# Adding an expert's output bias by a matmul instead of on VectorE, with the row weight applied in the same VectorE pass

## The diff under test

The two bias operations change engines. b2 is read as 8 rows, multiplied by 16 and split into an f16 high part (ScalarE) and a low part (GpSimd), written to a small tensor in device memory, and read back as two rows of 2048 values into partitions 0 and 1 of `b2_rows`, which now lies on the attention's weights `WT`; GpSimd sets that buffer to zero once the attention no longer needs it. For each tile TensorE multiplies a 128x128 tile of the constant 16 by the expert's 256 columns of `b2_rows` and accumulates into the high side of `ps_y`. VectorE multiplies the low side by `slot_w`, and then the high side by `slot_w` and adds the two, straight into `y_sb`. ScalarE's pass over the rows is gone, and so is the 1 MB read of b2 on SyncE's queue. TensorE waits for `y_ok` where it waited for `y_sum_ok`; both come from VectorE's second operation.

```diff
-        b2_rows = xs[:, 0:E, :].rearrange("p e d -> p (e d)")
+        b2_raw = x2[0:E, 1, :]
+        b2_hi = sb("b2_hi", [E, D], F16)
+        b2_lo = sb("b2_lo", [E, D], F16)
+        b2_wide = WT[:, :, :, :].rearrange("p a k d -> p (a k d)")
+        b2_rows = b2_wide.bitcast(F16)
+        sixteen = sb("sixteen", [P, P], F16)
...
# SyncE
+                if t == 1:
+                    sp.wait_ge(s["b2_hi_ok"], 1)
+                    sp.wait_ge(s["b2_lo_ok"], 2)
+                    sp.dma_start(b2_split[0], b2_hi[:, :]).then_inc(s["b2_split_out"], 16)
+                    sp.dma_start(b2_split[1], b2_lo[:, :]).then_inc(s["b2_split_out"], 16)
...
+            sp.wait_ge(s["b2_zeroed"], 1)
+            sp.wait_ge(s["b2_split_out"], 32)
+            sp.dma_start(b2_rows[0:2, :], b2_split.rearrange("i e n -> i (e n)")).then_inc(s["b2_rows_in"], 16)
...
-            tokens_turned(1)
-            sp.wait_ge(s["out_in"], 16 * T)
-            sp.wait_ge(s["x2_ok"], T - 1)
-            sp.wait_ge(s["x2_last"], 1)
-            sp.dma_start(b2_rows, b2.rearrange("(o e) n -> o (e n)", o=1).to_broadcast([P, E * D])).then_inc(s["b2_in"], 16)
-            for q in range(2, NT):
+            for q in range(1, NT):
                 tokens_turned(q)
...
# GpSimd
+            pool.memset(sixteen[:, :], 16.0).then_inc(s["consts"], 1)
...
+            pool.wait_ge(s["b2_hi_ok"], 1)
+            pool.tensor_scalar(b2_raw[:, :], b2_raw[:, :], 16.0, None, ALU.mult).then_inc(s["b2_lo_ok"], 1)
+            pool.wait_ge(s["b2_lo_ok"], 1)
+            pool.tensor_tensor(b2_lo[:, :], b2_raw[:, :], b2_hi[:, :], ALU.subtract).then_inc(s["b2_lo_ok"], 1)
...
+            pool.wait_ge(s["o_ps"], T)
+            pool.memset(b2_wide, 0.0).then_inc(s["b2_zeroed"], 1)
...
# ScalarE
+            act.dma_start(b2_raw, b2).then_inc(s["b2_in"], 16)
...
+            act.wait_ge(s["b2_in"], 16)
+            act.activation(b2_hi[:, :], b2_raw[:, :], ACT.Copy, scale=16.0).then_inc(s["b2_hi_ok"], 1)
...
-            def rows_scaled(t):
-
-                with filled(act, tiles, t):
-                    act.wait_ge(s["y_sum_ok"], t + 1)
-                    act.wait_ge(s["slot_w_ok"], t + 1)
-                    wait(act, "scattered", t * 16 - 48)
-                    act.activation(y_sb[t % 4], y_low[t % 2], ACT.Copy, scale=slot_w[:, at(t)]).then_inc(s["y_ok"], 1)
...
# TensorE
                 if c < FC - 1:
                     pe.matmul(sides, hi, both, start=(c == 0), stop=False)
+                    if c == 0:
+                        pe.matmul(ps_y[n][:, 0:D], sixteen[:, :], b2_of(e), start=False, stop=False)
                     mm = pe.matmul(ps_y[n][:, 0:D], lo, rhi, start=False, stop=False)
...
+            def b2_of(register):
+                return b2_bytes[:, bass.ds(pe.snap(pe.snap(register, min_val=0, max_val=E - 1) * (D * 2)), D * 2)]\
+                    .bitcast(F16)
...
-                        wait(pe, "y_sum_ok", q - 2)
+                        wait(pe, "y_ok", q - 2)
...
# VectorE, rows_out
                     dve.wait_ge(s["y_ps"], q)
-                    wait(dve, "y_ok", q - 2)
-                    if t == 0:
-                        dve.wait_ge(s["b2_in"], 16)
-                    v.scalar_tensor_tensor(out=y_low[m], in0=own, scalar=H_SCALE * W_SCALE, in1=ps_y[m][:, D:2 * D],
-                                           op0=ALU.mult, op1=ALU.add).then_inc(s["y_low_ok"], 1)
+                    dve.wait_ge(s["slot_w_ok"], q)
+                    wait(dve, "scattered", q * 16 - 64)
+                    v.tensor_scalar(y_low[m], ps_y[m][:, D:2 * D], slot_w[:, at(q - 1)], None, ALU.mult)\
+                        .then_inc(s["y_low_ok"], 1)
                     wait(dve, "y_low_ok", q)
-                    v.tensor_tensor(y_low[m], ps_y[m][:, 0:D], y_low[m], ALU.add).then_inc(s["y_sum_ok"], 1)
+                    v.scalar_tensor_tensor(out=y_sb[(k + 3) % 4], in0=ps_y[m][:, 0:D], scalar=slot_w[:, at(q - 1)],
+                                           in1=y_low[m], op0=ALU.mult, op1=ALU.add).then_inc(s["y_ok"], 1)
```

More of the change, by code:

```diff
@@ L64, in flamingo_layer @@
     XD = D + E
+    b2_split = nc.dram_tensor("b2_split", (2, E, D), F16).ap()
     xd = nc.dram_tensor("tokens_split", (N_TOK, XD), F32).ap()
@@ L269, in flamingo_layer @@
             wkvT_ps wkvT_ok0 wkvT_ok1 ctxT_ps ctxT_ok kv_ps kv_ok kv_out0 kv_out1 kv_out2 kv_out3
-            wT_ps wT_ok small_ps small_T gates_t b2_in
+            wT_ps wT_ok small_ps small_T gates_t b2_in b2_hi_ok b2_lo_ok b2_rows_in b2_split_out
             g_ctx g_ctxT_ps g_ctxT g_kv_ps g_kv g_stored
@@ L275, in flamingo_layer @@
             w_hi_ok w_lo_ok out_in
-            rt shifts_ok rt_exp comb_ok rt_ps row_ps row_ok pad_hot_ok pad_ps pad_ok span_ps span_ok from_ps from_ok prev_ok tables list_ps tile_ps tile_ok prev_ps comb_in
-            slot_w_ok gathered0 gathered1 gathered2 gathered3 xT_ps xT_ok xT_in0 xT_in1 h_ps silu_ok hhi_ok hlo_ok y_half y_ps y_low_ok y_sum_ok y_ok scattered out_done""".split()
+            rt shifts_ok rt_exp comb_ok rt_ps b2_zeroed row_ps row_ok pad_hot_ok pad_ps pad_ok span_ps span_ok from_ps from_ok prev_ok tables list_ps tile_ps tile_ok prev_ps comb_in
+            slot_w_ok gathered0 gathered1 gathered2 gathered3 xT_ps xT_ok xT_in0 xT_in1 h_ps silu_ok hhi_ok hlo_ok y_half y_ps y_low_ok y_ok scattered out_done""".split()
         s = {n: sem(n) for n in names}
@@ L474, in _ @@
             pool.memset(half[:, :], -0.5).then_inc(s["consts"], 1)
+            pool.memset(sixteen[:, :], 16.0).then_inc(s["consts"], 1)
             pool.memset(r_go[:, :, :], 1.0).then_inc(s["consts"], 1)
             pool.memset(far_ahead[:, :], -1.0).then_inc(s["consts"], 1)
-            pool.wait_ge(s["consts"], 6)
+            pool.wait_ge(s["consts"], 7)
             pool.affine_select(out=ident[:, :], in_=ident[:, :], compare_op=ALU.not_equal, fill=1.0, base=0,
@@ L486, in _ @@
                                pattern=[[1, P]], channel_multiplier=-1).then_inc(s["consts"], 1)
-            pool.wait_ge(s["consts"], 12)
+            pool.wait_ge(s["consts"], 13)
             pool.affine_select(out=far_ahead[:, :], in_=far_ahead[:, :], compare_op=ALU.not_equal, fill=4096.0, base=0,
@@ L847, in _ @@
             act.activation(xT[0].rearrange("p a c -> p (a c)"), ps_x16[:, 0:512], ACT.Copy).then_inc(s["xT_ok"], 1)
-            def rows_scaled(t):
-                with filled(act, tiles, t):
-                    act.wait_ge(s["y_sum_ok"], t + 1)
-                    act.wait_ge(s["slot_w_ok"], t + 1)
-                    wait(act, "scattered", t * 16 - 48)
-                    act.activation(y_sb[t % 4], y_low[t % 2], ACT.Copy, scale=slot_w[:, at(t)]).then_inc(s["y_ok"], 1)
             def moe(q, k, live):
-                if live(-2) and q >= FULL:
-                    rows_scaled(q - 2)
                 if live(0):
@@ L871, in moe @@
                                 .then_inc(s["silu_ok"], 1)
-                if live(-2) and q < FULL:
-                    rows_scaled(q - 2)
                 if q < UNITS - 4:
@@ L883, in _ @@
             tiles = tile_count(act)
-            expert_steps(moe, 2, 2)
+            expert_steps(moe, 2, 0)
         @block.tensor
@@ L895, in _ @@
             spin(28)
-            pe.wait_ge(s["consts"], 7)
+            pe.wait_ge(s["consts"], 8)
             pe.wait_ge(s["seg_f"], 1)
@@ L1145, in up_chunk, with down_chunk @@
                     mm.then_inc(s["h_ps"], 1)
-            def down_chunk(q, n, c, first):
+            def down_chunk(q, n, c, first, e):
                 both = weights_at(first, KC + c // 4, 0, c % 4 * D, 2 * UC).rearrange("p (a c) -> p a c", a=2)[:, :, 0:D]
@@ L1170, in first_tokens @@
                 mm.then_inc(s["xT_ps"], 1)
+            b2_bytes = b2_rows[:, :].bitcast(U8)
+            def b2_of(register):
+                return b2_bytes[:, bass.ds(pe.snap(pe.snap(register, min_val=0, max_val=E - 1) * (D * 2)), D * 2)]\
+                    .bitcast(F16)
             first_place = []
@@ L1197, in moe @@
                         .then_inc(s["prev_ps"], 1)
+                if q == 1:
+                    pe.wait_ge(s["b2_rows_in"], 16)
                 if k == 3 and q < FULL - 4:
@@ L1207, in moe @@
                         pe.wait_ge(s["hlo_ok"], q * 2)
-                        wait(pe, "y_sum_ok", q - 2)
+                        wait(pe, "y_ok", q - 2)
                         for c in range(FC):
-                            down_chunk(q - 1, n, c, first)
+                            down_chunk(q - 1, n, c, first, down)
                     if live(1):
@@ L1232, in moe @@
                         if live(-1):
-                            down_chunk(q - 1, n, c, down_first)
+                            down_chunk(q - 1, n, c, down_first, down)
                 if k == 2 and q + 2 < FULL + 4:
@@ L1246, in _ @@
             v = nc.vector
-            dve.wait_ge(s["consts"], 10)
+            dve.wait_ge(s["consts"], 11)
```

(15 more changed lines are left out.)

## The computation

```python
# after the attention: x = x + tanh(g_xattn) * attention(layernorm(x), ctx, ...)
gate_probs = softmax(x_norm @ gate_w.T)
top_v, top_i = top_k(gate_probs, 2)
comb_w = einsum('bsk,bske->bse', top_v, onehot(top_i))
for e in range(E):
    h = silu(x_norm @ w1[e] + b1[e])
    y = h @ w2[e] + b2[e]
    out = out + y * comb_w[..., e:e + 1]
x = x + tanh(g_ffn) * out
```

## The kernel as it stood

| what | value |
|---|---|
| measured time, median of 3 | 344.77 us (344.48 to 346.27) |
| the profiled execution's own time | 344.77 us |
| its span in the trace | 342.9 us |
| granted clock of TensorE, mean | 0.979 |
| busy TensorE / VectorE / ScalarE / GpSimd | 91% / 73% / 55% / 58% |
| chain that ended last, by engine | TensorE 64%, VectorE 21%, issue 5%, ScalarE 3% |
| L855, ScalarE, rows by their weight | 37 times, 509 ns each, 18.8 us |
| L1587, VectorE, b2 onto the low side | 37 times, 417 ns each, 15.4 us |
| L1590, VectorE, high side onto that (10 of them, 200 to 250 us) | 424 ns each |
| L1157, TensorE, high half of h, 512 columns | 259 times (37 tiles x 7 chunks) |

### One profiled run, no edit

The page is one execution under the profiler, slowest core; times in us unless marked ns, Lnnn a source line. Parts: engine busy times, 40 slices in busy tenths (PEclk is TensorE's granted clock), DMA queues, the critical chain, the costliest instruction groups (busy, mean ns, idle before and its releaser), DMA issues.

```text
span 342.9 us, 11216 instructions
## 1 busy us (share of the span) xinstructions
PE 312.0 (91%) x3305; PEld 253.4 (74%) x3305; DVE 250.8 (73%) x593; ACT 189.5 (55%) x526; POOL 198.6 (58%) x223
## 2 busy tenths in 40 slices
PE   7798989999998869999999999999999998999920
PEld 6457878888898658788878887878878776778710
DVE  4759999999998957868877688786886865464610
ACT  2451355665475358666767667667676655455410
POOL 2456889887764053346666666676676655663330
PEclk9899999999999999999999999999999999999985
DMA  7799999999899746245453553544545455453320
GB/s 249 235 341 417 403 419 404 414 405 387 292 381 383 259 105 161 39 76 77 67 95 56 89 88 60 93 66 79 85 68 86 79 66 95 54 94 45 35 22 10
DMA packets 51097, 58.96 MB, mean 172 GB/s; under 512 B 24424, under 2 KB 45120, under 8 KB 48864
## 3 DMA queue, kind: packets, MB, share of 16 engines
q0 software_dynamic: 9408, 26.63, 31.7%
q1 hardware_dynamic: 36320, 28.22, 26.8%
q10 hardware_dynamic: 5312, 3.37, 3.2%
HBM read 43.32 MB, written 10.16 MB: 156 GB/s over the span
## 4 chain that ended last, share of the span: by engine, by line
PE 64%; DVE 21%; issue 5%; ACT 3%; DMA 2%; POOL 2%; ACTq 0%; DVEq 0%; SPq 0%; POOLq 0%
PE ps L1143 29%; PE ps L1157 16%; PE ps L1158 8%; DVE ps L1312 5%; DVE sel L1308 2%; PE ps L1163 2%; DVE w_parts L1308 2%; PE ps L920 2%; DMA w_parts<-in_L_xattn_Wkv 2%; DVE xs L1344 1%; PE ps L1162 1%; PE ps L979 1%; DVE rden L1331 1%; DVE ps L1316 1%; PE ps L988 1%
## 5 line engine op out<-in xcount | busy, mean ns | idle before, releaser
L1143 PEld LDWEIGHTS ps<-sel,w_parts 128*128 x1776 | 120.9, 98 | 35.9 <-issue 4.0
L1143 PE MATMUL ps<-sel,w_parts 128*128 128x128 f16 x1776 | 142.1, 219 | 2.2 <-ACT sel L847 1.0
L627 POOL DMA_INDIRECT out<-sel x37 | 59.2, 1601 | 80.0 <-ACT sel L855 62.9
L869 ACT ACTIVATE sel<-ps,b1T 128x128 f32<-128x128 f32 x296 | 83.4, 368 | 29.7 <-PE ps L1143 26.2
L1157 PE MATMUL ps<-w_parts,sel 128*128 x259 | 96.0, 379 | 0.4 <-issue 0.3
L1158 PE MATMUL ps<-w_parts,sel 128*128 x259 | 70.6, 273 | 0.0
L1535 DVE SCALAR_TENSOR_TENSOR w_parts<-w_parts (+1 forms) x32 | 39.2, 1230 | 32.1 <-ACT w_parts L838 19.9
L619 POOL DMA_INDIRECT sel<-tokens_split,sel x37 | 45.1, 1219 | 16.9 <-DVE sel L1517 10.3
L1550 DVE SCALAR_TENSOR_TENSOR sel<-sel 128x512 f16<-128x512 f32 x74 | 51.2, 692 | 2.5
L1548 DVE TENSOR_SCALAR sel<-sel 128x512 f16<-128x512 f32 x74 | 31.9, 432 | 16.5 <-ACT sel L869 16.2
L855 ACT ACTIVATE sel<-xn,sel 128x256 f32<-128x256 f32 x37 | 18.8, 509 | 37.8 <-DVE xn L1590 34.1
(11 more groups left out here) (223 smaller groups left out, 423.2 us busy)
## 6 DMA issues: line engine op xcount, KB each, us to landing
w_parts<-in_L_ffn_w SPq DMA_DIRECT2D x16, 1024.0 KB
out<-xs SPq DMA_DIRECT2D x16, 128.0 KB
tokens_split<-xsplit ACTq DMA_DIRECT2D x13, 128.0 KB, 6.0
xs<-in_x ACTq DMA_DIRECT2D x2, 512.0 KB, 7.2
xs<-in_x SPq DMA_DIRECT2D x2, 512.0 KB, 6.9
near_rows<-w_parts SPq DMA_DIRECT2D x4, 256.0 KB, 6.2
xs<-in_L_ffn_b SPq DMA_DIRECT2D x1, 1024.0 KB
sel<-tokens_split,sel POOLq DMA_INDIRECT x37
```

Source lines behind the costliest of these rows:

```text
L627: pool.indirect_dma_start(out_rows, bass.IndirectOffsetOnAxis(slot_row[:, at(q - 1)], 0), y_sb[(k + 3) % 4], None, compute_op=ALU.add).the ...
L869: act.activation(h32[n][:, c * P:c * P + P], ps_h[n][:, c * P:c * P + P], ACT.Silu, bias=biases[:, c:c + 1], scale=1.0 / (X_SCALE * W_SCALE))\
L1143: mm = pe.matmul(ps_h[n][:, c * P:c * P + P], w, xx, start=(i == 0), stop=(i == len(products) - 1))
```

## Measured

The kernel now needs 1.2% more time.

The changed kernel takes 349.89 us (349.18 to 349.98, 4 runs) beside 345.5 us of the kernel before (4 runs: the three of the table above and a fourth of 346.23 us): ratio 1.0125, 95% interval 1.0098 to 1.0151. It is slower by 4.4 us. The profiled execution has a span of 347.5 us, 4.6 us more than the 342.9 us of before.

What follows compares the result with a forecast made beforehand. The prediction took the expert stage to be bound by TensorE and summed 344.77 + 4.1 (new matmuls) - 0.6 (end) + 0.2 (allowance) = 348.5 us, range 346.8 to 349.8, with chance 0.83 of slower by over 0.5%.

Steps and rivals of the forecast that it cites:

- the price of the new work: Expert stage, TensorE: one more matmul of 256 columns per tile, 0.11 us each, 37 x 0.11 = 4.1 us.
- the 4.1 us forecast: Expert stage, TensorE: 37 matmuls of 256 columns at 0.11 us each, at the clock of the rows read.
- the rest of the change: Outside the new matmul: minus 0.6 us at the kernel's end, plus 0.2 us allowance ahead of the expert stage.
- ScalarE's pass, 509 ns a tile: Expert stage: ScalarE's 509 ns per tile, removed by the change, is not on the path while TensorE is full.
- the weight load of the constant tile: TensorE, each tile: this load should hide under the 0.21 us of the matmul ahead of it.
- matmul follows matmul: Expert stage, TensorE: after three longest waits of 1.4, 1.0 and 1.0 us, two before the first tile, no gaps.
- The end: Last tile no longer passes through ScalarE between VectorE and the scatter: minus 0.52 us and its hand-over, summed as 0.6.
- VectorE's passes: Expert stage, each tile: VectorE still makes two passes of the same size and has slack.
- The allowance ahead of the stage: Ahead of the expert stage: small work on ScalarE, GpSimd and SyncE, of which 0.2 us reaches the path.
- The strongest way to the other side: Pipeline also loses three TensorE waits, 3.4 us, so not slower: 345.1 us; chance of within 0.5% 0.12.
- TensorE's three long waits: TensorE from 120 us to the end: 1.4, 1.0 and 1.0 us, two of them before the first tile.
- Giving the 1 MB read of b2 no price: Queue that brings the tokens: the read disappears, worth nothing since TensorE shows no wait for tile 2 onwards.

## Afterwards

### Why the prediction missed by a little

The forecast was 3.7 us slower (348.5 us, range 346.8 to 349.8); measured were 4.4 us slower, 349.89 us, which is 0.09 us over the range. The direction was right. Half of the 1.4 us between 348.5 and 349.89 us is the baseline: the forecast started from 344.77 us, the median of three runs, and with a fourth run it is 345.5 us. The step that failed is the price of the new work: the prediction counted its columns on the array and put the instructions that feed the array at nothing. The other half is 0.1 to 0.4 us more for the matmul and its address than the 4.1 us forecast, and 0.5 us for the rest of the change, forecast at 0.4 us less and measured at 0.1 us more; each of these is within the spread of the runs. That the 4.1 us came so near was in part luck, as the run with 16 columns below shows.

A tile's time below is the distance in the trace from the last down matmul of the tile ahead of it to its own. A fourth tile is the one that follows the register loads on TensorE's queue: two loads of four registers each, once in four tiles, with the expert and the places of the weights of those four tiles.

**Main cause of the outcome.** TensorE has no slack in the expert stage, neither in its array nor in the queue of instructions that feeds it, and the change gives it one matmul and one address instruction per tile. With both left out and all else of the change kept, the kernel took 345.39 us, 1.0003 times the kernel before. With the matmul at a constant address it took 348.1 us (1.009), with the address worked out 349.89 us (1.0125). The matmul with its address thus costs 4.2 us by the ratios and 4.5 us by the medians. ScalarE's pass, 509 ns a tile, was not on the path: taking it away brought nothing that the runs can measure.

**The columns were sized right, but they are not what the kernel pays for.** The prediction put 256 columns at 0.11 us, 37 times, 4.1 us. Every ordinary tile went from 5.28 to 5.39 us, and the weight load of the constant tile hid. But with the bias on 16 columns, which by columns should bring the kernel down to about 346.5 us, it took 349.05 us. The Trainium skill, "TensorE: Matmul & The Clock Gate", section "Wait — 56ns, not 53.3ns?", puts the distance of matmuls at full clock at their columns over 2.4 GHz plus about 2.5 ns, which as an estimate is 0.109 us for 256 columns; the trace agrees (0.11 us from the start of the new matmul to the next start). The same section has a floor of about 25 ns however few the columns; with the bias on 16 columns only the matmul took 0.03 us, which agrees.

**The missing term: instruction supply.** The prediction said that from the first tile on "matmul follows matmul" and priced the new work by its columns only. TensorE's queue also loads eight registers every four tiles, and in the kernel before this costs next to nothing (fourth tiles 5.30 to 5.46 us). With the change the same tiles take 5.73 to 5.91 us; beyond the 0.11 us that is 1.9 us over six of them. Three runs show that this is the queue and not the array: with a constant address the stage got 2.0 us shorter; with 16 columns for 256 four tiles took 21.90 us for 21.95, the array's saving coming back as a longer pause behind the load; and with two such 16-column matmuls, each with its address, the kernel took 356.38 us, more than with the full 256 columns. With the two loads set two tiles apart, the pause split and stood behind each.

The Trainium skill, "Perfetto Trace Analysis", section "Tensor Engine Instruction (MATMUL, LD_WEIGHTS)", says that TensorE's sequencer decodes an instruction, pushes it into a queue and goes on to the next while the engine works. The trace agrees and lets the lead be read: it also holds TensorE's register instructions, which the views above leave out. A tile has 38 additions that work out addresses, 0.112 us apart where nothing holds them. The change adds one instruction a tile, which takes 0.128 us of the queue. "Lead" below is the time from the start of an address instruction to the start of its matmul, at the end of the tile ahead of a register load; "hold" is the time from the start of that address instruction to the next register instruction that is not a load (0.11 us where no registers are loaded). All are means over six fourth tiles of one execution each, in us.

| bias matmul on TensorE | lead | hold | fourth tile |
|---|---|---|---|
| kernel before (none) | 1.03 | 0.90 | 5.38 |
| change without matmul and address | 0.95 | 1.05 | 5.58 |
| change, constant address | 1.13 | 1.04 | 5.51 |
| change, 16 columns | 0.62 | 1.05 | 5.99 |
| change | 0.89 | 1.07 | 5.80 |
| change, two matmuls of 16 columns | 0.39 | 0.90 | 6.28 |

From none to one to two pairs the lead falls, and the pause grows as it does. But only 0.14 of the 0.31 us by which the changed kernel's fourth tiles exceed the old ones and the columns is lost lead; 0.17 us is that the loads themselves held the queue longer, and they did so without the matmul and its address as well. Against that run, and not the kernel before, the six fourth tiles pay 0.7 us beyond the columns and not 1.9. Four tiles took 21.36, 21.90 and 22.64 us with none, one and two pairs of an address instruction and a 16-column matmul per tile, which prices the first pair at 0.14 us and the second at 0.19 us a tile in that stretch; by the medians of the whole kernel they cost 0.10 and 0.20 us a tile. The first is the cheaper one; it still found lead to use up (0.95 us, then 0.62 and 0.39 us).

**The end was somewhat under-sized, and did not reach the total.** The prediction took 0.6 us off for the hop of the last tile through ScalarE. From the last down matmul of the last tile to the end of the span it was 0.93 us (15.45 to 14.52). The hop is gone, and the gap before the scatter starts is 1.67 us for 2.05; VectorE's two passes gave back 0.12 us (0.49 us each for 0.43). Yet with the matmul and its address left out the kernel took 1.0003 times its old time, about 0.1 us more, where this and the allowance below make 0.4 us less.

**VectorE's passes were not of the same size.** The prediction called them so. They take 484 ns each for 417 and 424, 0.13 us a tile. While TensorE is full this is off the path. At the last tile TensorE now waits 0.2 us for VectorE's split, and that tile takes 3.09 us for 2.73.

**The allowance ahead of the stage** of 0.2 us did not appear: the first tile ended 0.44 us earlier in the profiled execution. Other kernels with the same work ahead of the stage ended it between 138.3 and 139.6 us, around the 138.92 us of before, so nothing is built on its sign.

**The strongest way to the other side** was that TensorE's three long waits, 3.4 us in all, vanish with the 1 MB read of b2 and ScalarE's pass. None did: 1.3, 0.8 and 1.1 us stayed, and the last of them belongs to two register loads of 0.77 us each. Giving the 1 MB read of b2 no price was right: without it the kernel before took 0.9991 times its time (0.9968 to 1.0015).

**What stays open.** With neither matmul nor address the changed kernel should have been 1.4 us faster than before and was not. The trace shows where this went, but not why. The register loads held the queue 1.05 us for 0.90 at each fourth tile; yet with two matmuls of 16 columns, and all else of the change kept, they held it 0.90 us. And single tiles are longer because TensorE's queue stood until the last part of a transposing load of tokens had landed: 1.0 us near 160 us without the matmul, 0.8 us there with the constant address, 0.3 us in the changed kernel and with 16 columns, and 0.5 and 0.9 us (at 187 and 198 us) in the kernel before without the read of b2, so they can't be put down to VectorE's new passes. The profiled executions of the kernel before, of the change with two 16-column matmuls and of the change with its register loads apart have no such wait. Each is one execution, so whether the change brings these waits and the longer loads is not shown.

### What to carry to other kernels

Moving work to a full engine adds to the kernel's time, whatever it saves on engines with slack: look for the idle time ahead of the engine that sets the pace before taking work off the others. On a TensorE that runs many short matmuls, price a new one by its place in the instruction queue too: address instructions with a register operand and register loads are paid when the queue's lead is used up, and it shows as pauses at the tiles that follow a register load, so compare tile by tile and not only the ordinary one. A matmul made narrower saves little (0.8 us here, for 16 columns instead of 256) while its address instruction is what the array waits for. Working out an address once and reusing it, and loading registers seldom, should help; neither was tried here.

### What the runs showed of the hardware that was not expected

- A matmul of 16 columns costs the array 0.03 us, but with its address instruction the kernel takes nearly as long as with 256 columns (349.05 and 349.89 us), and a second such pair adds 7.3 us over 37 tiles, 0.2 us each.
- On TensorE's queue a register instruction that adds to an address takes 0.112 us, the one that works out an expert's address 0.128 us. A load of four registers takes 0.33 us at its shortest, and up to 0.63 us in the changed kernel; the two loads of three registers late in the stage take 0.77 us each there.
- TensorE is shown as busy through most of a pause: its matmul rows overlap there as elsewhere, since a row's length holds latency. The pause at a fourth tile (0.46 us for 0.22 us from the last matmul of one tile to the first of the next) is seen only in the distance of starts.
- In the profiled execution of the changed kernel the granted clock was 0.50, the 1.2 GHz level, between 126 and 128 us, after TensorE had waited 1.3 and 0.8 us ahead of the first tile (windows: busy us of PE, PEld, DVE, ACT, POOL, granted clock, DMA share, GB/s). With the register loads apart it was 0.57 and 0.58 over the two stretches from 126 to 130 us, and in the kernel before without the read of b2 0.50 from 126 to 128 us; in the other four runs, and in the kernel before, it was 1.00 there.

```profile
124.00:126.00 2.00, 1.15 (x14) 0.93 (x12) 0.00 (x0) 1.61 (x3) 0.18 (x1) 0.77 0.41 98
126.00:128.00 2.00, 2.00 (x22) 2.00 (x20) 1.55 (x2) 1.19 (x3) 0.98 (x1) 0.50 0.38 86
128.00:130.00 2.00, 2.00 (x32) 1.87 (x31) 1.79 (x3) 1.35 (x6) 0.76 (x2) 0.87 0.08 30
```

The first tile ended at 138.40 to 139.07 us in the three executions with the dip and at 138.33 to 139.55 us in the five without it, so the dip is no part of the result.
